# Constant bfloat16 matmuls on TensorE at the waits between two passes of a four-stage layer kernel

## The chip, the core and the metric

The kernel runs on one core of a Trainium2 chip. The metric is the device time of one execution in microseconds (us); lower is better.

## What is computed

Eight batch rows of 1024 tokens with 128 features pass through four residual blocks, each followed by a layer norm. The reference, cut to its core:

```python
x = _layernorm(x + _L0_attn_ref(x, ...))   # A: arccos-kernel attention over 512 learned keys
x = _layernorm(x + _L0_ffn_ref(x, ...))    # B: 8 experts, top 2 weighted by a gate, relu
x = _layernorm(x + _L1_attn_ref(x, ...))   # C: conv, silu, then a state space scan
x = _layernorm(x + _L1_ffn_ref(x, ...))    # D: 8 experts, top 1, 128 slots each, gelu
# inside B
logits = xf @ Wr + br
# inside C
dt = softplus(xs @ W_dt + b_dt)            # xs: 256 channels x 1024 steps
Bs = xs @ W_x                              # 16 states
h = h * exp(-A_exp * dt_t) + Bs_t          # the scan over the 1024 steps, one per channel and state
y = (sum(h) + D * x_t) * silu(z)
```

## The kernel before

The kernel is written engine by engine. A function `schedule` (L303) walks through a fixed list of parts and each of the five engines (TensorE, VectorE, ScalarE, GpSimd and the DMA queue of SyncE) runs its own version of each part, in that order; counters (semaphores) tie the engines together. Turn `i` works on several batch rows at once: the scan of row `i` (block C) runs beside the experts of row `i+1` (block B), both in the part `mix_and_scan`; then the parts that follow take row `i+2` through block A, row `i+1` into block C, and row `i` through block D. There are ten turns, -2 to 7; in seven of them (-1 to 5) both A of a new row and C of another are at hand, the first has only A and turn 6 only C.

The change touches the last parts of a turn, the gap between block A's and D's matmuls and the next `mix_and_scan`. In the order of TensorE's queue they are:

- `c_delta` 0: the `W_dt` products (L1361, sixteen matmul records in the trace: one float32 matmul is recorded as two), a wait until VectorE has read the first two of their banks (`vrel_done`, L1364, raised by L1128), then sixteen float32 products with `W_x` of only 16 columns each (L1367, 32 records) into one of these banks.
- `b_turn`: eight transposes of the normed row `X1` (L1193, called by `turn`), which wait for VectorE's L820.
- `b_logits`: eight router products of 8 columns (L1200 in `logits`, 16 records), after ScalarE has copied the transposes (L608).
- `c_delta` 1: a wait for VectorE's three-way bfloat16 split of `Bs` (`bs3_done`; L1132, L841 to L845), then eight small transposes (L1373).
- `scan_ahead`: a wait for ScalarE's copy of these (L757, `bs3T_done`), then `spread` (L1239), which lays one state's `Bs` over all partitions. The first scan (VectorE, L905) needs a spread and a decay (ScalarE, L618, after L757 in its queue).
- `b_route` 1: the first expert product (`up`, L1209), a wait for the split gate (`g3_done`), eight small transposes (L1335). ScalarE's copy (L727) follows, and then `mix_and_scan` starts with a gate product (L1217).

ScalarE runs `b_turn`'s copies (L608), then `c_delta` 1's Abs (L748), which VectorE's second L1128 and the split wait for.

Of the kernel before, what the change touches and what calls it, by code (L numbers as in the profile page):

```python
# [10 lines left out]
def build_layer_stack(  # L11
# [16 lines left out]
    P = 128  # L28
    NB, T, H = x_in.shape
    NT = T // P  # L30
    CH = 512
    NC_ = T // CH
    TPC = CH // P
# [25 lines left out]
    with ctx:  # L59
# [11 lines left out]
        def raised(name, b, k):  # L71

            return b * per[name] + k
# [1103 lines left out]
        def _(pe):  # L1177
# [7 lines left out]
            ins.then_inc(setup_pe, 1)  # L1185
            pe.wait_ge(setup_a, 4)

            def turn(b, src, bank, done, wait_name, wait_k):

                pe.wait_ge(sems[wait_name], raised(wait_name, b, wait_k))  # L1190
                for t in range(NT):
                    h, r = t // TPC, t % TPC
                    ins = m.transpose(PS[:, bank + h, r * P:(r + 1) * P], src[:, t, :], ident[:, :])  # L1193
                    if r == TPC - 1:
                        ins.then_inc(sems[done], 1)

            def logits(b, xT, w, bank, xT_done, done):
                pe.wait_ge(sems[xT_done], raised(xT_done, b, 2))
                for t in range(NT):
                    ins = m.matmul(PS[:, bank, t * E:(t + 1) * E], xT[:, t * P:(t + 1) * P], w[:, :],  # L1200
                                   start=True, stop=True)
                ins.then_inc(sems[done], 1)

            def up(b, j):

                h, e, f = j // (E * NFB), j // NFB % E, j % NFB
                if j >= 2:
                    pe.wait_ge(sems["relu_done"], raised("relu_done", b, j - 1))
                m.matmul(PS[:, Z0 + j % 2, :], w1b_s[:, e, f * P:(f + 1) * P], XT1[:, h * CH:(h + 1) * CH],  # L1209
                         start=True, stop=True).then_inc(sems["z_ps_done"], 1)  # L1210
# [46 lines left out]
            def part(what, b, c=None, a=None, d=()):  # L1257
# [21 lines left out]
                        down(b, NJ - 1)  # L1279
                elif what == "scan_ahead":  # L1280
                    if c.start == 0:
                        pe.wait_ge(sems["bs3T_done"], raised("bs3T_done", b, 1))
                        pe.wait_ge(sems["vrel_done"], raised("vrel_done", b, 4))
                        spread(b, 0)
# [41 lines left out]
                elif what == "b_turn":  # L1326
                    turn(b, X1, 0, "x1T_ps_done", "x1_done", 1)
                elif what == "b_logits":
                    logits(b, XT1, wr_s, 2, "x1T_done", "lgB_ps_done")
                elif what == "b_route" and c == 1:  # L1330
                    pe.wait_ge(weights_in, W_ALL)
                    up(b, 0)
                    pe.wait_ge(sems["g3_done"], raised("g3_done", b, 1))
                    for t in range(NT):
                        ins = m.transpose(g3T_ps[0:3 * E, t * P:(t + 1) * P],  # L1335
                                          g3[:, t].rearrange("p a e -> p (a e)"), identb[:, :])
                    ins.then_inc(sems["g3T_ps_done"], 1)
                elif what == "c_turn":
                    turn(b, X2, 6, "x2T_ps_done", "x2_done", 1)
                elif what == "c_in":  # L1340
                    pe.wait_ge(sems["x2T_done"], raised("x2T_done", b, 2))
                    for what_in, first_d, done in (("xs", 0, "xs_ps_done"), ("z", ND, "z_in_ps_done")):
                        for k in range(ND * NC_):
                            if what_in == "xs" and k == 2:
                                need_rows(pe, "put_done", b)
                            if what_in == "z":
                                pe.wait_ge(sems["xs_done"], raised("xs_done", b, k + 1))
                            d, h = first_d + k // NC_, k % NC_
                            m.matmul(PS[:, in_bank(k), :], win_s[:, d * P:(d + 1) * P],  # L1349
                                     XT2[:, h * CH:(h + 1) * CH], start=True, stop=True)\  # L1350
                                .then_inc(sems[done], 1)
                    pe.wait_ge(sems["zs_done"], raised("zs_done", b, 4))
                elif what == "c_delta" and c == 0:
                    done = b if b == NB - 1 else b - 1
                    if done > 0:
                        pe.wait_ge(sems["yD_done"], raised("yD_done", done, 0))
                    pe.wait_ge(sems["xa_done"], raised("xa_done", b, ND))
                    for d in range(ND):
                        for h in range(NC_):
                            for i in range(ND):  # L1360
                                ins = m.matmul(PS[:, 4 + NC_ * d + h, :], wdt_s[:, i, d * P:(d + 1) * P],  # L1361
                                               XA[:, i, h * CH:(h + 1) * CH], start=(i == 0), stop=(i == ND - 1))
                            ins.then_inc(sems["dt_ps_done"], 1)
                    pe.wait_ge(sems["vrel_done"], raised("vrel_done", b, 2))  # L1364
                    for t in range(NT):
                        for i in range(ND):
                            ins = m.matmul(PS[:, 4, t * NS:(t + 1) * NS], XA[:, i, t * P:(t + 1) * P],  # L1367
                                           wx_s[:, i, :], start=(i == 0), stop=(i == ND - 1))
                    ins.then_inc(sems["bs_ps_done"], 1)
                elif what == "c_delta":  # L1370
                    need_apart(pe, "bs3_done", b, 1)
                    for t in range(NT):
                        ins = m.transpose(bs3T_ps[0:3 * NS, t * P:(t + 1) * P],  # L1373
                                          bs3[:, t].rearrange("p a n -> p (a n)"), identb[:, :])
                    ins.then_inc(sems["bs3T_ps_done"], 1)
                elif what == "d_turn":
                    turn(b, x3(b), 4, "x3T_ps_done", "x3_done", 1)
                elif what == "d_route":
                    logits(b, XT3, wg_s, 4, "x3T_done", "lgD_ps_done")
                elif what == "d_slots":  # L1380

                    pe.wait_ge(sems["mask_done"], raised("mask_done", b, 1))
                    pos_ps = PS[:, 5, 0:NT * E].rearrange("p (t e) -> p t e", e=E)
                    m.matmul(pos_ps, before[:, :], maskb[:, :, :], start=True, stop=False, skip_group_check=True)
                    for t in range(NT - 1):
                        ins = m.matmul(pos_ps[:, t + 1:NT, :], onesb[:, :],
                                       maskb[:, t:t + 1, :].to_broadcast([P, NT - 1 - t, E]),
                                       start=False, stop=(t == NT - 2), skip_group_check=True)
                    ins.then_inc(sems["pos_ps_done"], 1)
                elif what == "d_slots_turn":  # L1390
                    turn(b, XD, 4, "xdT_ps_done", "slots_loaded", 16)
                elif what == "d_ffn":
                    for e in range(E + 1):
                        if e < E:
                            pe.wait_ge(sems["xdT_done"], raised("xdT_done", b, 2))
                            if e >= 2:
                                pe.wait_ge(sems["gelu_done"], raised("gelu_done", b, e - 1))
                            for f in range(NFD):
                                ins = m.matmul(PS[:, 6 + e % 2, f * P:(f + 1) * P],  # L1399
                                               w1d_s[:, e, f * P:(f + 1) * P], XDT[:, e * P:(e + 1) * P],  # L1400
                                               start=True, stop=True)
                            ins.then_inc(sems["g_ps_done"], 1)
                        if e:
                            pe.wait_ge(sems["gelu_done"], raised("gelu_done", b, e))
                            h, r = (e - 1) // TPC, (e - 1) % TPC
                            for f in range(NFD):
                                ins = m.matmul(PS[:, 4 + h, r * P:(r + 1) * P], GE[:, (e - 1) % 2, f, :],  # L1407
                                               w2d_s[:, e - 1, f, :], start=(f == 0), stop=(f == NFD - 1))
                            ins.then_inc(sems["yD_ps_done"], 1)
# [33 lines left out]
```

## Time and profile before

| | us |
|---|---|
| median of 3 runs | 1799.88 (1798.31 to 1807.79) |
| the profiled execution | 1800.84, its span 1799.1 |
| TensorE matmul busy | 1341.2 (75%) |
| VectorE busy | 1407.5 (78%) |
| ScalarE busy | 992.7 (55%) |
| GpSimd busy | 636.1 (35%) |

The span runs from the first to the last instruction. The granted clock is the share of TensorE's 2.4 GHz that it was given; 0.50 means 1.2 GHz. In the timeline a bracket behind a row is the idle time of the engine before it and what ended it.

### The profile page before, as it was taken

Reading aid. Unit: us, or ns where it says so; the run is one execution under the profiler, and the core shown is the slowest. Engines: PE = TensorE matmul, PEld = TensorE weight load, DVE = VectorE, ACT = ScalarE, POOL = GpSimd, SP = SyncE. Lnnn points to the kernel's source line nnn. Section 1 sums busy time; section 2 is a strip of 40 time slices with the busy share of each in tenths; the row PEclk is TensorE's granted clock in tenths of the full one; section 3 lists DMA queues with packets and bytes.
Section 4 is the critical chain, followed back from the end, with each engine's and each line's share of the span. In section 5 each row is a group of like instructions: output and inputs, shape, how many; then the busy total and the mean of one; then the engine's idle time right before and its main releaser. Section 6 shows DMA issues by size and latency. Waiting matters only on the chain.

```text
span 1799.1 us, 16053 instructions
## 1 busy us (share of the span) xinstructions
PE 1341.2 (75%) x5036; PEld 690.5 (38%) x5036; DVE 1407.5 (78%) x2594; ACT 992.7 (55%) x1312; POOL 636.1 (35%) x410
## 2 busy tenths in 40 slices
PE   2489688767878788787878787798878788776533
PEld 1333432344235622373236422472236423551123
DVE  4536889988998799879998799868997899519911
ACT  4344656375637566565738565665638564355312
POOL 1000046323642265234632355224532365243311
PEclk9589769986998788997999689986999699887756
DMA  7000000000000100010000000010000000020001
GB/s 195 12 0 1 12 1 1 1 11 24 1 0 11 36 1 24 2 45 1 24 0 23 24 24 0 8 39 1 23 1 25 11 24 1 12 59 12 12 23 35
DMA packets 53334, 34.12 MB, mean 19 GB/s; under 512 B 7145, under 2 KB 50072, under 8 KB 53248
## 3 DMA queue, kind: packets, MB, share of 16 engines
q1 hardware_dynamic: 49152, 25.05, 5.0%
q0 software_dynamic: 4096, 8.05, 1.5%
q8 instruction: 39, 0.64, 0.2%
q14 instruction: 47, 0.39, 0.1%
HBM read 20.32 MB, written 13.11 MB: 19 GB/s over the span
## 4 chain that ended last, share of the span: by engine, by line
PE 28%; issue 25%; DVE 24%; ACT 18%; POOL 2%; DMA 1%; DVEq 0%; SPq 0%; POOLq 0%; ACTq 0%
PE PS L1209 7%; PE PS L1230 5%; DVE wide L905 4%; DVE bst L808 3%; DVE hidden L986 3%; PE PS L1367 2%; PE PS L1407 2%; PE PS L1239 2%; PE PS L1193 2%; PE PS L1399 2%; ACT wide L697 2%; ACT wide L698 2%; ACT wide L707 1%; ACT wide L705 1%; PE PS L1292 1%
## 5 line engine op out<-in xcount | busy, mean ns | idle before, releaser
L905 DVE TENSOR_TENSOR_SCAN wide<-wide,PS 128x1024 f32<-128x1024 f32 x256 | 584.6, 2284 | 12.3 <-ACT wide L618 9.5
L525 POOL TENSOR_TENSOR XS<-XS,wide 128x1024 f32<-128x1024 f32 x210 | 419.2, 1996 | 302.1 <-DVE clear_of L917 302.1
L1209 PE MATMUL PS<-XT,w1b_s 128*128 128x512 f32 x512 | 323.9, 719 | 0.0
L647 ACT ACTIVATE hidden<-PS,b_s 128x512 f32<-128x512 f32 x256 | 174.7, 683 | 245.3 <-DVE hidden L986 172.3
L618 ACT ACTIVATE wide<-DT,nega 128x1024 f32<-128x1024 f32 x256 | 289.7, 1138 | 27.8 <-DVE wide L905 26.9
L1230 PE MATMUL PS<-hidden,w2b_s 128*128 128x512 f32 x512 | 281.8, 637 | 11.1 <-DVE hidden L986 11.1
L986 DVE TENSOR_TENSOR hidden<-hidden,PS 128x512 f32<-128x512 f32 x256 | 170.2, 668 | 46.6 <-PE PS L1217 43.9
L1230 PEld LDWEIGHTS PS<-hidden,w2b_s 128*128 128x128 f32 x512 | 98.0, 199 | 145.2 <-issue 110.6
L1239 PE MATMUL PS<-bs3T,sel_bs 48*128 48x512 bf16 x512 | 112.9, 444 | 53.0 <-DVE wide L905 42.4
L540 POOL TENSOR_TENSOR DT<-DT,hidden 128x1024 f32<-128x1024 f32 x16 | 37.4, 2342 | 307.8 <-DVE DT L1128 242.4
L1217 PE MATMUL PS<-g3T,sel_gate 24*128 24x512 bf16 x128 | 52.1, 407 | 99.3 <-DVE hidden L986 92.5
L1209 PEld LDWEIGHTS PS<-XT,w1b_s 128*128 128x128 f32 x512 | 87.0, 209 | 77.0 <-issue 73.3
L1239 PEld LDWEIGHTS PS<-bs3T,sel_bs 48*128 48x128 bf16 x512 | 24.6, 95 | 204.9 <-DVE wide L905 135.8
L1323 PE MATMUL PS<-qw,wide 128*128 128x128 f32 x512 | 65.9, 294 | 48.2 <-DVE wide L1054 48.1
L1217 PEld LDWEIGHTS PS<-g3T,sel_gate 24*128 24x128 bf16 x128 | 11.7, 92 | 201.4 <-DVE hidden L986 166.7
L548 POOL TENSOR_TENSOR held_p<-bias_bc 128x1 f32<-128x1 f32 x8 | 1.5, 194 | 235.7 <-DVE put_i L1161 235.7
L1323 PEld LDWEIGHTS PS<-qw,wide 128*128 128x128 f32 x512 | 64.4, 209 | 51.2 <-DVE wide L1054 26.7
L574 ACT ACTIVATE lnv<-mv,eps_l 128x8 f32<-128x8 f32 x32 | 9.6, 301 | 134.8 <-DVE mv L814 134.8
L550 POOL DMA_INDIRECT slot_x<-X,put_i x64 | 72.9, 1139 | 23.7 <-issue 23.7
L1349 PE MATMUL PS<-XT,win_s 128*128 128x512 f32 x128 | 74.3, 734 | 6.5 <-DVE XS L1108 2.8
L1315 PE MATMUL PS<-XT,knT 128*128 128x512 f32 x128 | 63.9, 648 | 20.4 <-DVE wide L1038 12.1
L1128 DVE TENSOR_SCALAR DT<-PS,bdt_s 128x512 f32<-128x512 f32 x32 | 22.4, 740 | 71.0 <-ACT hidden L748 71.0
(191 smaller groups left out, 2263.6 us busy)
## 6 DMA issues: line engine op xcount, KB each, us to landing
X<-_attn_hidden_states_dram SPq DMA_DIRECT2D x8, 512.0 KB, 4.1
XD<-slot_x SPq DMA_DIRECT2D x8, 512.0 KB, 5.0
slot_y<-Y SPq DMA_DIRECT2D x8, 512.0 KB, 3.2
out_dram<-Y SPq DMA_DIRECT2D x7, 512.0 KB, 3.5
w1d_s<-in_L_ffn_W_dram SPq DMA_DIRECT2D x1, 2048.0 KB
w2d_s<-in_L_ffn_W_dram SPq DMA_DIRECT2D x8, 256.0 KB
w1b_s<-in_L_ffn_W_dram SPq DMA_DIRECT2D x1, 1024.0 KB
w2b_s<-in_L_ffn_W_dram SPq DMA_DIRECT2D x8, 128.0 KB
```

The source lines that it names most:

```text
L525: g.tensor_tensor(out=YX[:, d, :], in0=first, in1=HS[:, k % N_H, :], op=ALU.add)\
L550: g.indirect_dma_start(out=slot_x, out_offset=bass.IndirectOffsetOnAxis(ap=put_i[:, t:t + 1], axis=0), in_=x3(b)[:, t, :], in_offset=None, ...
L618: s.activation(dA[:, k % N_A, :], DT[:, d, :], ACT.Exp, scale=nega[:, d, n_:n_ + 1])\
L647: s.activation(HR[:, j % 2, :], PS[:, Z0 + j % 2, :], ACT.Relu, bias=b1_s[:, e, f:f + 1]).then_inc(sems["relu_done"], 1)
L905: v.tensor_tensor_scan(HS[:, k % N_H, :], dA[:, k % N_A, :], flat(PS[:, bank:bank + 2, :]), 0.0, ALU.mult, ALU.add)\
L986: v.tensor_tensor(out=HG[:, j % 3, :], in0=HR[:, j % 2, :], in1=PS[:, GATE, :], op=ALU.mult).then_inc(sems["hg_done"], 1)
L1209: m.matmul(PS[:, Z0 + j % 2, :], w1b_s[:, e, f * P:(f + 1) * P], XT1[:, h * CH:(h + 1) * CH], start=True, stop=True).then_inc(sems["z_ps_d ...
L1230: m.matmul(PS[:, ACC, :], w2b_s[:, e, f, :], HG[:, j % 3, :], start=False, stop=(j % (E * NFB) == E * NFB - 1)).then_inc(sems["oB_acc_done ...
L1239: ins = m.matmul(PS[:, SPR + 2 * (k % 2) + h, :], sel_bs[rows, k % NS:k % NS + 1].to_broadcast([3 * NS, P]), bs3T[rows, :], start=True, st ...
L1315: ins = m.matmul(PS[:, bank + i - i2, :], knT[:, i * P:(i + 1) * P], XT1[:, h * CH:(h + 1) * CH], start=True, stop=True)
L1323: ins = m.matmul(PS[:, 2 + h, r * P:(r + 1) * P], L1[:, h, i, r * P:(r + 1) * P], qw[:, i, :], start=(i == 0), stop=(i == NI - 1))
L1349: m.matmul(PS[:, in_bank(k), :], win_s[:, d * P:(d + 1) * P], XT2[:, h * CH:(h + 1) * CH], start=True, stop=True)\
```

## The change

A helper `keep_clock(bank, times)` issues matmuls of a constant 128 x 128 bfloat16 tile (`onesb`, stationary) with another (`identb`, repeated four times: 512 columns) into a PSUM bank that nothing reads. It is called at six places: six times before the `vrel_done` wait of `c_delta` 0, once between each two of its eight groups of L1367, once between each two of the eight products of `b_logits`, six times before the `bs3_done` wait, four times before the `bs3T_done` wait, and twelve times after `up(b, 0)` before the `g3_done` wait. That is 42 in a turn with all parts. No other engine's queue changes.

```diff
+            def keep_clock(bank, times):
+
+                for _ in range(times):
+                    m.matmul(PS[:, bank, :], onesb[:, :], identb[:, :].unsqueeze(1).to_broadcast([P, TPC, P]),
+                             start=True, stop=True)
...
-            def logits(b, xT, w, bank, xT_done, done):
+            def logits(b, xT, w, bank, xT_done, done, spare=None):
...
                     ins = m.matmul(PS[:, bank, t * E:(t + 1) * E], xT[:, t * P:(t + 1) * P], w[:, :],
                                    start=True, stop=True)
+                    if spare is not None and t < NT - 1:
+                        keep_clock(spare, 1)
...
                     if c.start == 0:
+                        keep_clock(3, 4)
                         pe.wait_ge(sems["bs3T_done"], raised("bs3T_done", b, 1))
...
-                    logits(b, XT1, wr_s, 2, "x1T_done", "lgB_ps_done")
+                    logits(b, XT1, wr_s, 2, "x1T_done", "lgB_ps_done", 3)
...
                     up(b, 0)
+                    keep_clock(3, 12)
                     pe.wait_ge(sems["g3_done"], raised("g3_done", b, 1))
...
+                    keep_clock(0, 6)
                     pe.wait_ge(sems["vrel_done"], raised("vrel_done", b, 2))
                     for t in range(NT):
+                        if t:
+                            keep_clock(0, 1)
                         for i in range(ND):
                             ins = m.matmul(PS[:, 4, t * NS:(t + 1) * NS], XA[:, i, t * P:(t + 1) * P],
...
                 elif what == "c_delta":
+                    keep_clock(3, 6)
                     need_apart(pe, "bs3_done", b, 1)
```

TensorE's queue between the `W_dt` products and the small transposes of `Bs` (`XA` are block C's activations, `wx_s` and `wr_s` the weights of `Bs` and of the router, `X` and `XT` block B's input and its transpose). Before:

```order
L1361 MATMUL PS<-XA,wdt_s 128x512 x8
L1367 MATMUL PS<-wx_s,XA 128x16 x16
L1193 MATMUL PS<-ident,X 128x128 x8
L1200 MATMUL PS<-wr_s,XT 128x8 x8
L1373 MATMUL PS<-identb,bs 48x128 x8
```

The same stretch now (L1371, L1380, L1199, L1206 and L1387 are the five lines above, and L1191 is `keep_clock`):

```order
L1371 MATMUL PS<-XA,wdt_s 128x512 x8
L1191 MATMUL PS<-identb,onesb 128x512 x6
L1380 MATMUL PS<-wx_s,XA 128x16 x2
L1191 MATMUL PS<-identb,onesb 128x512
...
L1199 MATMUL PS<-ident,X 128x128 x8
L1206 MATMUL PS<-wr_s,XT 128x8
L1191 MATMUL PS<-identb,onesb 128x512
...
L1191 MATMUL PS<-identb,onesb 128x512 x6
L1387 MATMUL PS<-identb,bs 48x128 x8
```

Nothing has changed its place; the two lists of small float32 products, which stood unbroken, are now cut into eight pieces each by a bfloat16 matmul.

## Rows read from the trace of the kernel before

**Rows 1.** Granted clock of the whole execution: core, span, mean clock.

```profile
core 0: 1799.1 us, clock 0.844
```

**Rows 2.** Stretches: from:to, length, busy us of each engine, PEclk, DMA.

```profile
803.50:834.20 30.70, 22.71 (x84) 14.34 (x85) 24.54 (x54) 15.50 (x20) 8.27 (x4) 0.50 0.00 0
834.20:864.00 29.80, 24.84 (x68) 8.01 (x66) 29.50 (x55) 17.61 (x25) 17.95 (x9) 1.00 0.00 1
```

**Rows 3.** Stretches of the first and last of the seven full gaps.

```profile
224.00:236.00 12.00, 7.69 (x31) 4.90 (x30) 9.35 (x22) 8.02 (x11) 2.34 (x1) 0.50 0.00 1
...
1414.00:1431.00 17.00, 9.70 (x36) 4.54 (x35) 15.33 (x36) 9.31 (x12) 4.44 (x2) 0.50 0.00 0
```

**Rows 4.** Timeline of TensorE in one gap: start us, us, what, count, [idle before].

```profile
802.66 6.22 PE L1367 MATMUL PS<-wx_s,XA 128*128 128x16 f32 x32 [1.64 <-DVE DT L1128]
808.72 1.95 PE L1193 MATMUL PS<-ident,X 128*128 128x128 f32 x8
811.35 3.58 PE L1200 MATMUL PS<-wr_s,XT 128*128 128x8 f32 x16 [0.69 <-ACT XT L608]
817.27 1.02 PE L1373 MATMUL PS<-identb,bs 128*48 128x128 bf16 x8 [2.34 <-DVE bs L845]
...
825.73 1.03 PE L1335 MATMUL PS<-identb,g 128*24 128x128 bf16 x8 [3.11 <-DVE g L845]
```

**Rows 5.** Timeline of VectorE in the same gap and after it.

```profile
805.36 2.14 DVE L820 TENSOR_SCALAR X<-XL,mv,rstd 128x128 f32<-128x128 f32 x8
811.91 1.41 DVE L1128 TENSOR_SCALAR DT<-PS,bdt_s 128x512 f32<-128x512 f32 x2 [4.41 <-ACT hidden L748]
...
814.72 2.40 DVE L845 CAST bs<-bsr 128x128 bf16<-128x128 f32 x1
...
820.88 2.29 DVE L905 TENSOR_TENSOR_SCAN wide<-wide,PS 128x1024 f32<-128x1024 f32 x1 [0.71 <-ACT wide L618]
...
837.14 0.69 DVE L986 TENSOR_TENSOR hidden<-hidden,PS 128x512 f32<-128x512 f32 x1 [0.25 <-PE PS L1217]
```

**Rows 6.** Timeline of ScalarE in the same gap.

```profile
818.33 1.19 ACT L757 ACTIVATE bs3T<-PS 48x512 bf16<-48x512 bf16 x2 [3.70 <-PE PS L1373]
...
819.66 3.21 ACT L618 ACTIVATE wide<-DT,nega 128x1024 f32<-128x1024 f32 x3
```

**Rows 7.** Timeline of TensorE: the same kinds of small products elsewhere, at full clock.

```profile
753.34 1.95 PE L1200 MATMUL PS<-wg_s,hidden 128*128 128x8 f32 x16 [1.52 <-ACT hidden L608]
...
1607.85 3.64 PE L1367 MATMUL PS<-wx_s,XA 128*128 128x16 f32 x32
```

**Rows 8.** Timeline of TensorE: neighbours of float32 and bfloat16, either clock.

```profile
793.99 7.03 PE L1361 MATMUL PS<-XA,wdt_s 128*128 128x512 f32 x16
...
828.39 2.08 PE L1209 MATMUL PS<-XT,w1b_s 128*128 128x512 f32 x2
830.40 0.61 PE L1239 MATMUL PS<-bs3T,sel_bs 48*128 48x512 bf16 x2
830.94 2.08 PE L1209 MATMUL PS<-XT,w1b_s 128*128 128x512 f32 x2
...
834.92 0.82 PE L1227 MATMUL PS<-g3T,b_p 24*128 24x512 bf16 x3
...
843.11 1.02 PE L1230 MATMUL PS<-hidden,w2b_s 128*128 128x512 f32 x2
844.07 0.39 PE L1239 MATMUL PS<-bs3T,sel_bs 48*128 48x512 bf16 x2
844.39 1.12 PE L1209 MATMUL PS<-XT,w1b_s 128*128 128x512 f32 x2
```

**Rows 9.** Timelines of TensorE (turn -2) and of TensorE, ScalarE (turn 6).

```profile
92.22 1.03 PE L1335 MATMUL PS<-identb,g 128*24 128x128 bf16 x8 [3.83 <-DVE g L845]
...
1613.40 1.02 PE L1373 MATMUL PS<-identb,bs 128*48 128x128 bf16 x8 [1.91 <-DVE bs L845]
...
1616.63 5.30 ACT L618 ACTIVATE wide<-DT,nega 128x1024 f32<-128x1024 f32 x5 [0.98 <-POOL DT L540]
```

## The prediction

> **What bounds the kernel now.** I read the mean clock first, then the stretches, then TensorE's timeline in one gap, then the two engines that wait for it. TensorE was granted 0.844 of its clock on average [rows 1], so about 560 us of the span ran at 1.2 GHz (twice the missing 0.156 of 1799). Much of that lies in one place. From 803.5 to 834.2 the clock is 0.50, behind that 1.00 [rows 2], and the later parts of all seven full gaps look the same [rows 3]. What is the half clock worth there? Not half of the stretch. From 834 on VectorE is busy 29.5 of 29.8 us [rows 2]: the scans bound the kernel, and even with TensorE still slow VectorE's first wait for it, at 837.14, is 0.25 us [rows 5]. A faster clock can pay only between the `W_dt` products and the first scan at 820.88.
>
> There the chain is: L1367 keeps TensorE busy until 808.88, while the input of the transposes L1193 was ready at 805.36 + 2.14 = 807.50 [rows 4, 5]. The transposes start at 808.72, ScalarE copies them and makes Abs, for which VectorE had waited 4.41 us at 811.91 [rows 5]; from there VectorE's split ends at 817.12, L1373 follows at 817.27 [rows 4], then ScalarE's copy and decay [rows 6], for which the first scan waits [rows 5]. The router's products L1200 end at 814.93, 2.3 us before L1373 can start [rows 4]: they have slack, but stand ahead of L1373 in the same queue.
>
> **The change part by part.** First the price of one constant matmul. In a row of bfloat16 matmuls each costs (0.82 - 0.39) / 2 = 0.215 us at full clock (L1227) [rows 8], so 0.43 at half, by the ratio of the clocks. Between float32 products it is dearer. Float32 records of 512 columns follow each other every (7.03 - 0.59) / 15 = 0.43 us (0.59 is the modelled length of one) (L1361) [rows 8]; so the pair L1230 at 843.11 should be done in 0.86, but the bfloat16 L1239 starts 0.96 behind it, and the float32 L1209 0.32 behind that [rows 8]: 0.10 to enter and 0.32 to leave, 0.42 us. At half clock leaving takes 830.94 - 830.40 = 0.54, and entering at least the same 0.10 (the pair ahead took 2.01 against 1.72) [rows 8]: 0.64 us. The streaming alone is 0.215 and 0.43; these are the lower ends.
>
> The Trainium skill says otherwise (TensorE: Matmul & The Clock Gate, "Step-by-step: what each phase is for" and "Back-to-back issue gap"): a weight load is pulled ahead of matmuls in flight, and a warm 512-column bfloat16 matmul follows its neighbour after 216 ns. By that the price would be 0.22 and 0.43 us, and the sum below about +32 us instead of +55. The neighbours of mixed type in this trace disagree by 0.2 us each time [rows 8], so I keep 0.42 and 0.64.
>
> *Six before `vrel_done`.* 6 x 0.215 = 1.3 us in a wait of 1.64 [rows 4]: nothing.
>
> *Seven inside L1367.* A record costs 3.64 / 32 = 0.114 us at full clock [rows 7] and, by L1200's records of the same kind, 3.58 / 16 = 0.22 at half [rows 4]. The loop is then 32 x 0.114 + 7 x 0.42 = 6.6 us at full clock, and 7.2 + 4.5 = 11.7 at half. Does the clock hold? Before, it fell 0.84 us into this loop, and neither the rest of the loop nor the transposes nor L1200 brought it back; it rose at 834.2, after the first 512-column products of the expert loop [rows 2, 4, 8]. The new loop is for the most part the same small products, so its nearest row is the loop itself, and I let the clock fall, later than before because of the six wide ones in front: half of the loop at each clock, 9.15 us, against 6.22 before. L1367 ends at 811.8, the transposes come 2.9 us later. Bounds: 6.6 us (0.4 later) and 11.7 (5.5 later).
>
> *The transposes* stay at half clock: 1.95 us as before [rows 4]. ScalarE's copy, Abs and VectorE's split move by 2.9, to 820.0.
>
> *Seven inside `b_logits` and six behind it.* At half clock 3.58 + 7 x 0.64 + 6 x 0.43 = 10.6 us, from 811.35 + 2.9. TensorE comes to L1373 at 824.9, but the split is done at 820.0. Here the constant matmuls, meant for a wait, become the wait: another 4.8 us, 7.7 in all.
>
> *Four before `bs3T_done`.* 0.9 to 1.7 us beside ScalarE's copy of 1.19 [rows 6]; the spread had slack to the scan, which waits for the decay: nothing.
>
> *Twelve before `g3_done`.* 12 x 0.215 = 2.6 us in a wait of 3.11 [rows 4]. The six, the four and these twelve are wide, as were the products after which the clock rose at 834.2, and only eight transposes stand among them: I take full clock here, so nothing. At half clock they are 5.2 and cost 2.1.
>
> *What is given back:* L1373's row of 1.02 [rows 4] at full clock about 0.3 shorter, and the wait of 0.25 at 837 [rows 5]: 0.6 together. A full gap loses 7.7 - 0.6 = 7.1 us. Times seven: 50.
>
> *The two other gaps.* In turn 6 (no block B ahead) L1367 runs at full clock straight behind L1361 [rows 7], and nothing hides the first six: 1.3 + 7 x 0.42 = 4.2 us on the path to L1373, of which ScalarE's decay had 0.98 to spare [rows 9]: +3. In turn -2 only `b_logits` and the twelve are there: +4.5, and the 12 fit into what the wait of 3.83 becomes [rows 9]; an earlier full clock at the start of its expert loop gives some 2 back: +2. Sum: 50 + 5 = 55. On the profiled execution's 1800.84 (span 1799.1 and 1.7 around it) that is 1856; the median of the runs is 1 us lower: **1855 us**.
>
> **The rivals.**
>
> *The loads are hidden, the clock still falls* (the page's rule above as a mechanism). L1367: half of 3.64 + 7 x 0.215 = 5.1 and half of 7.2 + 3.0 = 10.2, 7.7 us, 1.5 late; `b_logits` and the six 3.58 + 3.0 + 2.6 = 9.2, TensorE at L1373 4.8 us later than before, less 0.6. Seven times 4.2 and 3 at the ends: +32, 1832 us. Against it: every mixed neighbour shown [rows 8].
>
> *The clock holds, the price is mine.* L1367 then ends at 809.3, the transposes take about 1.1 at full clock instead of 1.95, `b_logits` 1.95 [rows 7] + 2.9, the six 1.3: TensorE is at L1373 around 817.1, as before; 0.5 is saved behind it. Seven times -0.5 and +4: 1800 us, no change.
>
> *The clock holds and the loads are hidden: faster.* This is decided by two points: the clock must survive the loop, and a constant matmul must cost at most 0.22. Then L1367 ends at 802.66 + 3.64 + 1.5 = 807.8, the transposes start 0.9 earlier and are 0.9 shorter, L1373 saves 0.3 and the first scan stands about 2.3 us earlier. Seven times: -16, 1784 us. For it: TensorE would be idle for no long stretch. Against it: what the clock did in this loop before [rows 2, 4], and the mixed neighbours [rows 8].
>
> *The whole half-clock time is the loss.* Half of the 30.7 us [rows 2] in seven gaps would be 107 us, 1693 us. The Trainium skill gives that rule (TensorE: Matmul & The Clock Gate, "Terms": the penalty is about the throttled time times the part of the clock that is missing). Against it: in that stretch TensorE is busy 22.7 of 30.7 us and the path runs mostly through VectorE and ScalarE [rows 2, 5, 6].
>
> **How the numbers follow.** Forecast 0.60, hidden loads with a falling clock 0.18, no change 0.10, faster by 16 us 0.10, faster by 107 us 0.02. Differences under 0.5% (9 us) can hardly be told from no change. Slower by more: 0.60 + 0.18 = 0.78; within: 0.10; faster: 0.12. The forecast's own range runs from 1832 (hidden loads) to 1880: with L1367 and the twelve wholly at half clock a gap loses 5.5 - 2.9 + 2.1 = 4.7 us more, seven times 33, of which I take three quarters as the end. To hold 8 in 10 the range goes down to the case of no change, 1795, and leaves out the faster ones and the last of the dear end.
>
> **What would show it.** Right: L1367's row (now L1380) takes 8 to 10 us and starts at full clock and ends at half; the 14 constant matmuls between small products are each followed by the next float32 0.3 to 0.55 us later; L1373 (now L1387) follows TensorE's own work with no idle time before it, where before it had waited 2.34 us for VectorE; the first scan after the gap comes 6 to 8 us later; the start of the expert loop runs at full clock and VectorE gains nothing from that. Wrong: L1380 in about 5 us at full clock throughout (hidden loads), the granted clock near 1.00 from the `W_dt` products to the first scan, or an idle time before L1387 that ends with VectorE's split as before.

## The result: 0.5% faster, where 3% slower was forecast

| | us |
|---|---|
| before, median of 6 runs | 1799.21 (1798.31 to 1807.79) |
| the change, median of 6 runs | 1790.97 (1788.18 to 1793.48) |
| ratio, estimated over all the runs | 0.994, 95% interval 0.9916 to 0.9965 (the two medians alone give 0.995) |
| the change's profiled execution, and its span | 1788.18, 1786.4 |

The forecast was 1855 us, with a range of 1795 to 1880. The time lies below it, near the case to which 0.10 was given (1784 us, clock held and loads hidden). How much of that nearness is luck is said further down.

The page of the change: busy time of TensorE, the granted clock in 40 slices, and the constant matmuls.

```profile
PE 1353.2 (76%) x5372; PEld 684.5 (38%) x5372; DVE 1411.5 (79%) x2594; ACT 991.1 (55%) x1312; POOL 634.8 (36%) x410
...
PEclk9699899888998989999998889999999999886756
...
L1191 PE MATMUL PS<-identb,onesb 128*128 128x512 bf16 x336 | 100.3, 396 | 0.0
```

All 336 constant matmuls are there (42 in each of the seven full turns, 19 in turn -2 and 23 in turn 6), and the mean clock is 0.891 where it was 0.844 [rows 1]. The gap that the prediction followed now looks like this on TensorE (timeline; start us, us, what, count, idle before it):

```profile
788.59 7.03 PE L1371 MATMUL PS<-XA,wdt_s 128*128 128x512 f32 x16
795.46 1.46 PE L1191 MATMUL PS<-identb,onesb 128*128 128x512 bf16 x6
797.37 0.62 PE L1380 MATMUL PS<-wx_s,XA 128*128 128x16 f32 x4 [0.45 <-DVE DT L1128]
797.84 0.38 PE L1191 MATMUL PS<-identb,onesb 128*128 128x512 bf16 x1
798.05 0.51 PE L1380 MATMUL PS<-wx_s,XA 128*128 128x16 f32 x4
798.41 0.38 PE L1191 MATMUL PS<-identb,onesb 128*128 128x512 bf16 x1
798.63 0.51 PE L1380 MATMUL PS<-wx_s,XA 128*128 128x16 f32 x4
...
801.51 0.51 PE L1380 MATMUL PS<-wx_s,XA 128*128 128x16 f32 x4
802.27 1.09 PE L1199 MATMUL PS<-ident,X 128*128 128x128 f32 x8 [0.25 <-DVE X L820]
...
806.81 1.46 PE L1191 MATMUL PS<-identb,onesb 128*128 128x512 bf16 x6
810.02 0.61 PE L1387 MATMUL PS<-identb,bs 128*48 128x128 bf16 x8 [1.76 <-DVE bs L845]
...
813.41 2.75 PE L1191 MATMUL PS<-identb,onesb 128*128 128x512 bf16 x12
818.23 0.85 PE L1345 MATMUL PS<-identb,g 128*24 128x128 bf16 x8 [2.06 <-DVE g L845]
```

A constant matmul is followed by the next small product 0.21 us later (797.84 to 798.05), not 0.32. A group of four records and one constant takes 798.63 - 798.05 = 0.58 us; four records alone take 4 x 0.114 = 0.46 [rows 7]. So one costs 0.12 us by the group, and 0.14 by the loop, which takes 4.65 us instead of 3.64 with seven of them. The transposes now start when VectorE lets them, and L1387 waits 1.76 us for VectorE's split: nothing queues on TensorE. So the three signs that the prediction named for being wrong are all here: the loop in about 5 us at full clock, a clock near 1.00 up to the first scan, and an idle time before L1387 that ends with the split. The stretches of this gap and of what follows show the granted clock as the third number from the end:

```profile
795.50:818.50 23.00, 17.43 (x118) 11.31 (x117) 19.06 (x57) 9.36 (x14) 5.12 (x3) 1.00 0.08 24
818.50:825.30 6.80, 6.23 (x18) 1.65 (x14) 6.73 (x8) 5.38 (x6) 3.69 (x2) 0.50 0.00 0
```

In row 3 the clock holds from the `W_dt` products to L1345 and falls only then, behind the wait of 2.06 us. On VectorE:

```profile
804.65 1.41 DVE L1128 TENSOR_SCALAR DT<-PS,bdt_s 128x512 f32<-128x512 f32 x2 [2.44 <-ACT hidden L748]
...
807.47 2.41 DVE L845 CAST bs<-bsr 128x128 bf16<-128x128 f32 x1
...
813.38 2.29 DVE L905 TENSOR_TENSOR_SCAN wide<-wide,PS 128x1024 f32<-128x1024 f32 x1 [0.46 <-ACT wide L618]
```

VectorE's wait before L1128 fell from 4.41 to 2.44 us [rows 5], and the first scan starts 813.38 - 788.59 = 24.79 us after the first `W_dt` product, where it was 820.88 - 793.99 = 26.89 [rows 5, 8].

The table has two distances for each row of block C (row r has its gap in turn r - 1): from the start of the first `W_dt` product to that of the first scan, and from the start of the third to that of the seventh scan. The last two lines say how long after the start of the first scan TensorE's clock is full again, before the seventh scan. All are in us.

| row | 0 | 1 | 2 | 3 | 4 | 5 | 6 | 7 |
|---|---|---|---|---|---|---|---|---|
| gap, before | 25.07 | 25.70 | 26.62 | 26.89 | 27.18 | 27.06 | 26.93 | 16.94 |
| gap, change | 23.79 | 25.69 | 24.67 | 24.79 | 24.67 | 24.69 | 24.67 | 22.91 |
| scans 3 to 7, before | 16.30 | 11.71 | 13.90 | 13.61 | 16.30 | 16.41 | 13.57 | 10.92 |
| scans 3 to 7, change | 11.15 | 11.15 | 15.86 | 13.25 | 15.95 | 13.25 | 13.25 | 10.92 |
| clock full again, before | 23.1 | 11.5 | 14.0 | 13.4 | 23.0 | 23.3 | 13.3 | 11.8 |
| clock full again, change | 10.9 | 10.5 | 22.6 | 11.9 | 22.7 | 12.1 | 10.9 | 12.5 |

In rows 0 to 6 the later the clock is back, the longer the scans take. Back by 10.9 us in rows 0 and 1, or by 12.1 us in rows 2 to 6, it costs nothing: 11.15 and 13.25 us are the least that any version shows for these rows. In row 2 of the change the clock comes back only after 22.6 us:

```profile
620.50:637.60 17.10, 16.47 (x27) 4.07 (x25) 14.81 (x21) 10.53 (x12) 8.33 (x4) 0.50 0.00 1
```

Row 7 has no experts beside its scans and takes 10.92 us in both. Row 1's gap gained nothing (25.70 and 25.69 us): in the change the clock fell 15.8 us behind its first `W_dt` product and was down for 6.8 us.

The first seven gaps are 12.5 us shorter in all, and the first scans of the next loops 8.0. The last gap is 6.0 longer. The rest moves by little: row 0's first `W_dt` product comes 1.1 us later, the other parts together 0.7. That is 12.5 + 8.0 - 6.0 - 1.8 = 12.7, the 1799.1 - 1786.4 of the spans. The median of the runs moved by 8: the change's executions differ by 5 us among themselves, and this profile is the fastest of them.

### The profile page after: what moved, and what is told of

Same layout as the page of the kernel before. It is cut to its first block, busy times and chain, and to the rows that moved or that the text cites. A ratio compares the mean times of both kernels' runs of the same rounds, so it can differ in the third digit from the quotient of the medians.

```text
span 1786.4 us, 16725 instructions
## 1 busy us (share of the span) xinstructions
PE 1353.2 (76%) x5372; PEld 684.5 (38%) x5372; DVE 1411.5 (79%) x2594; ACT 991.1 (55%) x1312; POOL 634.8 (36%) x410
## 4 chain that ended last, share of the span: by engine, by line
DVE 28%; issue 27%; PE 24%; ACT 18%; POOL 2%; DMA 1%; DVEq 0%; SPq 0%; POOLq 0%; ACTq 0%
PE PS L1217 5%; DVE wide L905 4%; PE PS L1238 4%; DVE bst L808 3%; DVE hidden L986 3%; PE PS L1421 2%; PE PS L1413 2%; PE PS L1247 2%; ACT wide L697 2%; ACT wide L698 2%; ACT wide L707 1%; ACT wide L705 1%; PE PS L1199 1%; PE PS L1301 1%; POOL XS L525 1%
## 5 line engine op out<-in xcount | busy, mean ns | idle before, releaser
L1217 PE MATMUL PS<-XT,w1b_s 128*128 128x512 f32 x512 | 309.6, 689 | 0.0
L618 ACT ACTIVATE wide<-DT,nega 128x1024 f32<-128x1024 f32 x256 | 289.6, 1138 | 26.9 <-DVE wide L905 26.9
L1238 PE MATMUL PS<-hidden,w2b_s 128*128 128x512 f32 x512 | 280.7, 635 | 12.3 <-DVE hidden L986 12.2
L1247 PE MATMUL PS<-bs3T,sel_bs 48*128 48x512 bf16 x512 | 107.1, 420 | 46.8 <-DVE wide L905 43.7
L1217 PEld LDWEIGHTS PS<-XT,w1b_s 128*128 128x128 f32 x512 | 83.2, 200 | 71.2 <-issue 68.2
L1191 PE MATMUL PS<-identb,onesb 128*128 128x512 bf16 x336 | 100.3, 396 | 0.0
L1332 PEld LDWEIGHTS PS<-qw,wide 128*128 128x128 f32 x512 | 64.5, 209 | 51.0 <-DVE wide L1054 26.6
L1324 PE MATMUL PS<-XT,knT 128*128 128x512 f32 x128 | 68.3, 686 | 20.4 <-DVE wide L1038 12.1
L1413 PE MATMUL PS<-XT,w1d_s 128*128 128x128 f32 x512 | 74.0, 295 | 5.8 <-ACT XT L768 5.8
```

The costliest lines, as they stand in the source:

```text
L618: s.activation(dA[:, k % N_A, :], DT[:, d, :], ACT.Exp, scale=nega[:, d, n_:n_ + 1])\
L1191: m.matmul(PS[:, bank, :], onesb[:, :], identb[:, :].unsqueeze(1).to_broadcast([P, TPC, P]), start=True, stop=True)
L1238: m.matmul(PS[:, ACC, :], w2b_s[:, e, f, :], HG[:, j % 3, :], start=False, stop=(j % (E * NFB) == E * NFB - 1)).then_inc(sems["oB_acc_done ...
L1247: ins = m.matmul(PS[:, SPR + 2 * (k % 2) + h, :], sel_bs[rows, k % NS:k % NS + 1].to_broadcast([3 * NS, P]), bs3T[rows, :], start=True, st ...
L1332: ins = m.matmul(PS[:, 2 + h, r * P:(r + 1) * P], L1[:, h, i, r * P:(r + 1) * P], qw[:, i, :], start=(i == 0), stop=(i == NI - 1))
L1413: ins = m.matmul(PS[:, 6 + e % 2, f * P:(f + 1) * P], w1d_s[:, e, f * P:(f + 1) * P], XDT[:, e * P:(e + 1) * P], start=True, stop=True)
```

## The experiments

**Theory 1**, formed on this result: a 128-row constant matmul hides the loading of the weights after it; the early ones (those up to L1387) keep the clock through the gap, the late ones into the next loop; the thirteen in the last gap stand on its path. The rivals stand with each run.

### Without the thirteen in the last gap

```diff
-                    keep_clock(0, 6)
+                    if b < NB - 1:
+                        keep_clock(0, 6)
...
-                        if t:
+                        if t and b < NB - 1:
```

> The change, but without the thirteen constant matmuls of c_delta 0 in the last row (turn 6's gap); all else as in the change. Theory 1 (they stand on the path there and push the bfloat16 split of VectorE under GpSimd's two long additions, so that gap grew from 16.9 to 22.9 us between the W_dt products and the first scan): that gap comes back to 17 us and the kernel is 5 to 6 us faster than the change, near 1785 us. Rival (the gap grew because the clock fell in it or because turn 6's queue had moved for another reason): the gap stays over 20 us and the time within 2 us of the change.

Measured: 1784.2 us median, ratio 0.991 (0.987 to 0.994), and a last gap of 16.95 us. Theory 1 holds for the gap. The time is where it had it, but six executions from 1780.3 to 1793.4 us can't tell that from the change's. The change's last gap on VectorE, and GpSimd beside it:

```profile
1594.66 0.29 DVE L1132 COPY bsr<-PS 128x128 f32<-128x128 f32 x1 [3.76 <-PE PS L1380]
1594.99 4.93 DVE L841 CAST bs<-bsr 128x128 bf16<-128x128 f32 x1
```

```profile
1595.18 4.63 POOL L540 TENSOR_TENSOR DT<-DT,hidden 128x1024 f32<-128x1024 f32 x2
```

and the same without the thirteen:

```profile
1597.99 0.29 DVE L1132 COPY bsr<-PS 128x128 f32<-128x128 f32 x1 [1.56 <-PE PS L1381]
1598.31 0.23 DVE L841 CAST bs<-bsr 128x128 bf16<-128x128 f32 x1
```

```profile
1600.71 4.65 POOL L540 TENSOR_TENSOR DT<-DT,hidden 128x1024 f32<-128x1024 f32 x2
```

The constants hold up the `W_x` loop; VectorE's split starts 2.2 us later, meets GpSimd's two additions, and a cast of 0.23 us takes 4.93, to about 0.1 us behind their end. The six in front of the loop are enough for this: in the version without singles, two headings below, the last gap is 22.67 us, and there an addition of 0.29 us runs into the same pair:

```profile
1595.66 5.45 DVE L842 TENSOR_TENSOR bsr<-bsr,bs 128x128 f32<-128x128 f32 x1
```

```profile
1596.31 4.64 POOL L540 TENSOR_TENSOR DT<-DT,hidden 128x1024 f32<-128x1024 f32 x2
```

The same meeting stands in each of the seven full gaps, before and after the change: L845, the last cast of the split, takes 2.4 us where it takes 0.23 in the last gap of the kernel before, and a GpSimd addition begins 0.02 us ahead of it. In row 3's gap of the kernel before, beside L845 at 814.72 [rows 5]:

```profile
814.71 2.34 POOL L540 TENSOR_TENSOR DT<-DT,hidden 128x1024 f32<-128x1024 f32 x1 [9.62 <-ACT hidden L753]
```

L1373 waits for that cast, so up to 2.4 - 0.23, some 2 us a gap, may lie there, an estimate that no run tried.

### All constant matmuls with 24 rows

```diff
-                    m.matmul(PS[:, bank, :], onesb[:, :], identb[:, :].unsqueeze(1).to_broadcast([P, TPC, P]),
+                    m.matmul(PS[:, bank, :], onesb[0:24, :], identb[0:24, :].unsqueeze(1).to_broadcast([24, TPC, P]),
```

> The change with every constant matmul cut from 128 to 24 contraction rows; 512 columns as before. Theory 1 (the price of 0.42 us that the prediction read from neighbours of 24 and 48 rows belongs to those shapes, and a 128-row constant matmul hides the next weights where these don't): the loop of L1380 takes 6 to 6.6 us instead of 4.65 at full clock, the constant matmul is followed by the next small product 0.32 us later instead of 0.21, and the kernel is slower than the change by 10 us or more. Rival (the 0.42 came from the waits on counters that those neighbours carry, not from rows): the loop takes 4.65 us, the time is that of the change within 3 us.

Measured: 1897.17 us, ratio 1.051 (1.047 to 1.056): 5% slower with the same number of matmuls of the same 512 columns. Gaps of 33.9 to 36.5 us. TensorE at the start of the loop of row 3:

```profile
848.17 0.39 PE L1191 MATMUL PS<-identb,onesb 24*128 24x512 bf16 x1
848.49 1.04 PE L1380 MATMUL PS<-wx_s,XA 128*128 128x16 f32 x4
849.46 0.60 PE L1191 MATMUL PS<-identb,onesb 24*128 24x512 bf16 x1
849.99 1.04 PE L1380 MATMUL PS<-wx_s,XA 128*128 128x16 f32 x4
```

The next product comes 0.32 us behind the first constant, as the prediction had it; then the clock falls (the four records take 1.04 us instead of 0.62) and a constant with its group takes 1.5 us. Theory 1 holds for the 0.32. It misses the loop, for which it had 6 to 6.6 us and which takes 8.8 to 10.9 in rows 0 to 6, because it let the clock hold. Price and clock changed together here, so the next run but one parts them.

### Without the fourteen between small products

```diff
-                        if t:
-                            keep_clock(0, 1)
...
-                    logits(b, XT1, wr_s, 2, "x1T_done", "lgB_ps_done", 3)
+                    logits(b, XT1, wr_s, 2, "x1T_done", "lgB_ps_done")
```

> The change without the seven constant matmuls inside the W_x loop and the seven inside b_logits; the four blocks (6, 6, 4, 12) stay. Theory 1 (the single ones carry the clock through the two loops of small products): the clock falls in or just behind the W_x loop in most of the seven full gaps, the gap from the W_dt products to the first scan is 26 to 27 us as before instead of 24.7, and the kernel is 5 to 14 us slower than the change. Rival (the blocks are enough, and the singles only cost their 0.15 us each): the gap is 24.7 us or less, the time the same or up to 3 us lower.

Measured: 1788.57 us, ratio 0.993 (0.990 to 0.995): not slower than the change. The clock does fall, and the gaps of rows 2 to 6 are 25.9 to 26.0, near theory 1's 26 to 27. Row 3's gap:

```profile
799.20:809.40 10.20, 8.91 (x38) 6.51 (x38) 6.62 (x16) 4.46 (x6) 2.34 (x1) 0.50 0.00 0
```

The `W_x` loop had ended at 798.65, so it ran at full clock, in 3.75 us, without any single in it. And the third to seventh scans take 13.25 us in all of these rows. In the total, theory 1 missed: what the singles gain in the gap, this version had back in the loop.

### Only the fourteen singles with 24 rows

The helper takes a number of rows; the two calls between small products pass 24, the blocks keep 128.

> The change with only the fourteen single constant matmuls cut to 24 rows; the blocks of 6, 6, 4 and 12 stay at 128. Theory 1 (a 24-row one does not hide the next weights): each is followed by the next small product after 0.32 us at full clock (0.54 at half) instead of 0.21, the W_x loop takes 6 us or more, the clock falls in it or behind it, the gap is 30 us or more, 1830 us or more. Rival (the loss with all of them at 24 rows came from the blocks, which no longer held the clock): the loop under 5 us, the time within 5 us of the change.

Measured: 1844.72 us, ratio 1.024 (1.021 to 1.027). TensorE in row 3's gap:

```profile
823.50 0.38 PE L1191 MATMUL PS<-identb,onesb 24*128 24x512 bf16 x1
823.82 0.62 PE L1380 MATMUL PS<-wx_s,XA 128*128 128x16 f32 x4
824.37 0.39 PE L1191 MATMUL PS<-identb,onesb 24*128 24x512 bf16 x1
824.68 0.62 PE L1380 MATMUL PS<-wx_s,XA 128*128 128x16 f32 x4
...
828.53 1.03 PE L1380 MATMUL PS<-wx_s,XA 128*128 128x16 f32 x4
...
841.40 2.72 PE L1191 MATMUL PS<-identb,onesb 128*128 128x512 bf16 x6
844.05 0.90 PE L1387 MATMUL PS<-identb,bs 128*48 128x128 bf16 x8
```

This is close to the forecast's gap. At full clock a group takes 824.68 - 823.82 = 0.86 us, so a single costs 0.86 - 0.46 = 0.40 (the prediction's 0.42). The clock falls inside the loop. L1387 follows TensorE's own work without a wait. The gaps of rows 2 to 6 are 33.1 to 33.4, 6.1 to 6.6 longer than before (predicted: 6 to 8 to the first scan), and the time is 10 us from the forecast's 1855. The six 128-row matmuls in front were the same as in the change; only the singles' rows differ.

Where the 0.40 comes from can be read from TensorE's weight loads (PEld), in the change first:

```profile
797.73 0.18 PEld L1191 LDWEIGHTS PS<-identb,onesb 128*128 128x128 bf16 x1
797.84 0.63 PEld L1380 LDWEIGHTS PS<-wx_s,XA 128*128 128x128 f32 x4
```

and with 24 rows:

```profile
823.50 0.09 PEld L1191 LDWEIGHTS PS<-identb,onesb 24*128 24x128 bf16 x1
823.81 0.52 PEld L1380 LDWEIGHTS PS<-wx_s,XA 128*128 128x128 f32 x4 [0.23 <-issue]
```

Behind 128 rows the next load starts with the constant matmul itself (797.84); behind 24 it starts 0.31 us after the constant's start at 823.50. This shows the first part of theory 1.

What the rows do to the clock, in rows 2 to 6, us behind the first `W_dt` product:

| version | six in front | singles | `W_x` loop ends | clock falls |
|---|---|---|---|---|
| before | none | none | 14.6 to 15.2 | 9.3 to 9.9 |
| all with 24 rows | 24 rows | 24 rows | 18.9 to 19.7 | 9.6 to 10.4 |
| without the fourteen | 128 rows | none | 12.4 to 12.5 | 12.9 to 13.8 |
| only the fourteen with 24 rows | 128 rows | 24 rows | 16.5 to 16.9 | 13.3 to 13.7 |
| the change | 128 rows | 128 rows | 13.3 to 13.4 | not before the first scan |

Constants of 24 rows leave the fall about where it is without them. The six of 128 rows put it off by 3 to 4 us, which is past the end of the loop as long as the loop takes 3.75 or 4.65 us, and inside it when 24-row singles stretch it to 8. The singles of 128 rows keep the clock up behind the loop. Only 24 and 128 rows were tried.

### Without the sixteen late ones, and with these alone

```diff
-                        keep_clock(3, 4)
...
-                    keep_clock(3, 12)
```

> The change without the four in scan_ahead and the twelve before g3_done; those of c_delta and b_logits stay. Theory 1 (two gains apart: the early ones shorten the gap to the first scan, the late ones the first scans of the next expert loop): the gap stays at 24.7 us in nearly all full turns, while the third to the seventh scan take 13.5 to 16.4 us again in more turns than with the change; 3 to 12 us slower than the change. Rival (the late ones do nothing, the loop's start being bound by VectorE as the prediction had it): scans as with the change, time within 2 us of it.

Measured: 1792.15 us, ratio 0.995 (0.993 to 0.997). Gaps of 24.67 in rows 2 to 6, as theory 1 had them, but a time like the change's, which was the rival's: of rows 0 to 6, four took more than the least of their kind for the third to seventh scan (12.7 to 16.3), in the change two. In these four the clock is full again 13.7 to 23.1 us behind the first scan, in the three others after 12.0 to 12.2.

> Only the four in scan_ahead and the twelve before g3_done; none in c_delta and b_logits. Theory 1 (two separate gains): the gap from the W_dt products to the first scan is 26 to 27 us as before, turn 6's gap 17, the third to seventh scan 11.2 or 13.3 us in most turns; 1786 to 1792 us. Rival (the late ones need the clock that the early ones hold, and cost time at half clock): first scans as before or worse, 1798 us or more.

Measured: 1782.24 us, ratio 0.990 (0.988 to 0.992). This is better than the whole change, and better than either theory had. The gaps are 25.3 to 26.9 us, near those of before, and the scans take 11.15 and 13.25 us in all rows but row 6 (13.39); the clock is full again by 10.9 us behind the first scan, in row 6 by 13.4. The wait before L1345 is short, since TensorE, at half clock in the gap, comes to the twelve later. In row 3:

```profile
812.38 2.75 PE L1191 MATMUL PS<-identb,onesb 128*128 128x512 bf16 x12
815.94 0.62 PE L1345 MATMUL PS<-identb,g 128*24 128x128 bf16 x8 [0.81 <-DVE g L845]
```

It is 0.81 us instead of 2.06. With the early ones in place the twelve may then end too soon; the next run tries that.

### More of the late ones

None in the last gap, twenty instead of twelve, and three more into bank 1 before the first gate product:

```diff
+                        if c is not None:
+                            keep_clock(1, 3)
                         pe.wait_ge(sems["g3T_done"], raised("g3T_done", b, 1))
...
-                    keep_clock(3, 12)
+                    keep_clock(3, 20)
```

> The change without the thirteen of c_delta 0 in the last row, with twenty instead of twelve before g3_done and three more (into a bank that is free there) before the first gate product of an expert loop that runs beside a scan. Theory 1 (what is left to gain is that the clock falls at the wait for the split gate, in turns whose third to seventh scan took 15.9 us instead of 13.25): all turns show 11.2 or 13.3 us there, the gap stays 24.7 us, the kernel is 3 to 8 us faster than the version without the thirteen alone, near 1778 us. Rival (the longer row of constant matmuls ends behind g3_done and delays its transposes): L1345's idle time before it is gone, the third scan comes later than 7.1 us behind the first, the time is the same or higher.

Measured: 1780.78 us, ratio 0.989 (0.987 to 0.991). Every row has its least time between the third and seventh scan, the gaps of rows 2 to 6 stay at 24.7, and the clock is full from the first `W_dt` product to the seventh scan in rows 0 to 6. What the twenty and the three do apart was not tried. The time is 12 us under the change on the same chip:

> The change itself, on the same chip as these, to compare with: 1788 to 1794 us.

Measured: 1792.96 us, ratio 0.995 (0.993 to 0.997). In its profile three of the seven rows took 15.9 to 16.0 us for these scans: rows 3, 5 and 6, where in the first profile it was 2 and 4. In all five the clock comes back 22.6 to 23.1 us behind the first scan, in the others after 10.4 to 12.2. One and the same kernel loses them in different rows.

The same with blocks alone, no singles:

> As the one with more late constant matmuls and none in the last row's c_delta 0, but also without the seven inside the W_x loop and the seven inside b_logits. Theory 1: the clock falls in the gap, the first scan comes 1.2 us later a turn, 25.9 us, the rest as there: 6 to 9 us slower than it. Rival (the singles are not worth their place): the same time within 3 us.

Measured: 1784.58 us, ratio 0.991 (0.989 to 0.993). Gaps of 25.8 to 26.0 in rows 2 to 6, the scans at their least. The singles are worth 3.8 us here, more than the rival's nothing and less than theory 1's 6 to 9.

### The first turn

```diff
-                    logits(b, XT1, wr_s, 2, "x1T_done", "lgB_ps_done", 3)
+                    logits(b, XT1, wr_s, 2, "x1T_done", "lgB_ps_done", 3 if b else None)
...
-                    keep_clock(3, 20)
+                    keep_clock(3, 20 if b else 12)
```

> The version with more late constant matmuls and none in the last row's c_delta 0, and now also none inside the b_logits of the first row and twelve instead of twenty in its b_route (turn -2, where TensorE is at half clock and nothing hides them). Theory 1 (that turn's path waits for these products: the first W_dt products came at 212 us there and at 207 where they were missing): the first W_dt products at 207 to 209 us, the rest as there, 1776 to 1778 us. Rival (the start moved for another reason): 1780 us or more.

Measured: **1778.81 us, ratio 0.987 (0.985 to 0.989)**, the version with the lowest median, above theory 1's 1778 by a little. Row 0's first `W_dt` product starts at 207.41 us, as theory 1 had it; in the run that it is compared with, on the same chip:

> The version with more late constant matmuls again, on the chip of these, to compare with: 1779 to 1783 us.

Measured: 1780.69 us, ratio 0.988 (0.986 to 0.990), and 212.36 for that start. Of the 5 us only 2 arrive in the median, and the two versions' executions overlap (1776.7 to 1779.8 and 1778.6 to 1782.6), so this gain isn't clear of the noise. In the profiles 1.3 us of it is lost in row 1's gap, in which the clock fell for 6.8 us here and not there. The last one asks what the early ones add:

> Only the late ones, twenty (twelve in the first row) and three before the first gate product; none in c_delta and b_logits. Theory 1: gaps of 26.5 us, no more than those of the version with twelve, third to seventh scans at 11.2 and 13.3 us; 1781 to 1784 us, so the early ones are worth 4 to 6 us on top. Rival (the early ones gain in the gap what they lose elsewhere): the same time as with them within 2 us.

Measured: 1783.82 us, ratio 0.990 (0.988 to 0.993). So on this chip the early ones are worth 5 us against the version above, which has the same twelve and no singles in the first row, although the seven gaps are 25.2 to 26.6 us here and 23.8 to 25.8 there, 9.8 us apart in all. The profiles, whose spans are 3.5 us apart, show where the rest goes: from the last scan of a row to the next row's first `W_dt` product the version above takes 7.5 us more over the whole run. In rows 1, 2, 4 and 5 that stretch is 69.4 to 69.7 us there, against 68.0 to 68.4 here. TensorE in row 3's gap of the version with the lowest median, and its stretches:

```profile
809.23 4.48 PE L1191 MATMUL PS<-identb,onesb 128*128 128x512 bf16 x20
814.04 0.62 PE L1347 MATMUL PS<-identb,g 128*24 128x128 bf16 x8 [0.33 <-DVE g L845]
...
814.92 0.82 PE L1191 MATMUL PS<-identb,onesb 128*128 128x512 bf16 x3
815.77 0.39 PE L1225 MATMUL PS<-g3T,sel_gate 24*128 24x512 bf16 x1
```

```profile
790.00:818.00 28.00, 24.23 (x144) 13.86 (x142) 23.95 (x66) 13.83 (x20) 7.60 (x5) 1.00 0.08 24
818.00:850.00 32.00, 24.47 (x67) 7.93 (x66) 31.96 (x61) 18.65 (x26) 19.14 (x11) 1.00 0.00 1
```

The clock is full through this gap and the first 32 us of the loop, in which VectorE is busy for 31.96.

## Why the prediction was wrong, step by step

**The price of a constant matmul between small products: 0.42 us forecast, 0.12 to 0.14 measured.** This step failed, and it failed in the choice of the row. The neighbours in rows 8 are right, but they are bfloat16 matmuls of 48 and 24 rows, and the constant ones have 128. The rows of both shapes stood in the profile's columns, and the prediction took the type for what mattered. With 24 rows a single costs 0.40 us; with 128, on the same 512 columns, a third of that, and the weight loads show why. The rule of the Trainium skill against which the prediction decided (TensorE: Matmul & The Clock Gate, "Step-by-step: what each phase is for": weights are pulled ahead of matmuls in flight) is what the 128-row runs show, with the load 0.00 us behind the constant's start, and the 24-row runs don't, with 0.31.

**Half of the `W_x` loop at half clock: it held to the loop's end.** In all eight gaps of the change L1380 runs at full clock to its end. The prediction rightly let the six in front put the fall off; what it had wrong was the loop's length, which came from the price. Without singles the loop is over before the fall, which then comes just behind it; with those of 24 rows it isn't; with those of 128 there is no fall up to the first scan in six of the seven full gaps. The prediction took the old loop as the nearest row, but that loop had no wide matmuls in it or in front of it.

**The queue in front of L1373: 4.8 us forecast, none.** It followed from the two steps above, and is shown to be sound by the run with 24-row singles: there the price is 0.40, the clock falls, L1387 waits for TensorE alone and the gap grows by 6.1 to 6.6 us. The chain of the gap was read rightly; its two inputs were not.

**A faster clock can pay only between the `W_dt` products and the first scan: wrong.** This stood in the part on what bounds the kernel, on one row: VectorE's first wait of 0.25 us in row 3's loop [rows 5]. That reading called TensorE still slow at 837.14, but the clock had been full since 834.2 [rows 2]. In row 5's loop of the kernel before the same operation reads

```profile
1234.31 2.28 DVE L905 TENSOR_TENSOR_SCAN wide<-wide,PS 128x1024 f32<-128x1024 f32 x1
...
1239.23 0.69 DVE L986 TENSOR_TENSOR hidden<-hidden,PS 128x512 f32<-128x512 f32 x1 [2.64 <-PE PS L1217]
```

with a clock of 0.50 up to there and beyond:

```profile
1227.00:1244.00 17.00, 16.44 (x26) 4.15 (x26) 14.06 (x22) 10.05 (x12) 8.47 (x5) 0.50 0.00 0
```

Three of the seven rows lost 3 to 5 us there (16.3 and 16.4 us, against 13.25 and 11.15 with the clock up). The gain at the start of the loops, 0.25 us a turn in the sum, was 8.0 us in the profiled change. With the late ones alone it was 13.1 of the 18.8 us by which the profiled span is shorter.

**The last gap: +3 forecast, +6.0 measured.** The price on the path was 1.3 + 7 x 0.14 = 2.3 instead of 4.2 us, but behind it stood a collision that the prediction didn't look for: VectorE's cast beside GpSimd's additions. The rows show it with the thirteen, with the six alone, and gone with none.

**The first turn: +2 forecast, +1.1 measured** by the start of row 0's first `W_dt` product (209.29 us before). With twenty instead of twelve it is +3.1 (212.36), and with twelve and no singles -1.9 (207.41).

**The rivals.** The gap of the faster case was priced at 2.3 us a turn (the three terms that it names, 0.9, 0.9 and 0.3, make 2.1); the full gaps of rows 2 to 6 gave 2.0 to 2.5, rows 0 and 1 gave 1.3 and nothing. Its two conditions (the clock survives the loop, and at most 0.22 us a piece) both hold in the change. That its 1784 us came near is in part luck: its 16 us were gaps alone, where the gaps gave 12.5, and the 8.0 from the loops, which it had at nothing, about made up for the last gap and the first turn, which it left out. The rule that half of the throttled time is lost, 107 us, stays refuted: the version with the lowest median has its clock up in the seven gaps, but for 6.8 us in row 1's, and in the loops' starts, and gained 22 us.

What stays open: the two profiles of the change and the one without the thirteen have nineteen rows with a wait of 2.05 to 2.07 us before L1345. In eight of them the clock was full again 22.6 to 23.1 us behind the first scan, in eleven after 10.6 to 12.2, and no run shows why. Where the wait was 1.90 or 1.91 us (seven rows without the fourteen, six with 24-row singles, two of the change) the clock was back by 11.1 us or did not fall, and the scans stayed at their least. It also stays open why the stretch from a row's last scan to the next row's first `W_dt` product takes longer in the versions with the shorter gaps. Neither was tried apart.

## What to carry to other kernels

Constant matmuls in TensorE's waits pay only where the work behind the wait is bound by TensorE, so look at every turn of a loop, not at one, before deciding where that is. Fit their number to the wait, so that the block ends just ahead of what it waits for, and leave them out of turns in which nothing hides them, above all where a late start runs into another engine's work. When a cost is taken from a neighbouring row, match the partitions as well as the type: here 24 rows instead of 128 turned a gain of 0.5% into a loss of 2 to 5%.

## What the runs showed of the hardware

A bfloat16 matmul of 128 rows and 512 columns between small float32 products costs 0.12 to 0.14 us at full clock; one of 24 rows costs 0.40, and the next float32 record follows after 0.32 instead of 0.21 us, since its weights start to load 0.31 us behind the matmul's start and not with it. With all the constants at 24 rows TensorE's clock fell 9.6 to 10.4 us behind the first `W_dt` product, about as with none (9.3 to 9.9), in rows 2 to 6; with 128 rows it held up to the first scan there. A bfloat16 cast on VectorE that takes 0.23 us alone took 4.93 beside two GpSimd additions of 4.63 us in all, and 2.4 beside one of 2.34.
